# A transformer layer on eight cores: the second norm's scaling on another engine, its turn between two halves of the last contexts, modulation columns earlier

## The edit

- `second_scaled`: `x1 * rstd` of the second norm moves from VectorE to ScalarE, for both blocks.
- `contexts(3)` is issued in two halves, and `second_norm_turned(0)` stands between them. `up(0, 0)` is also cut: its fourth tile follows `output_projection(1)`.
- `columns(1)`, the last products of modulation columns, moves from behind `last_norm_turned(0)` to ahead of `second_norm_turned(1)`. `keep_warm` there runs 4 and 5 products in place of 7 and 1, in other places.
- `h2_hi` of block 1 is written from PSUM, beside `h2`, in place of being copied from `h2`.
- The first products of the experts go by `kt`; `routed(1)` stands between their high and their low half.
- `chunk_low(2)`, `chunk_high(2, 1, 2)`, `chunk_high(4)` and GpSimd's `chunk_low(3)` change their places in the lists.

The diff, cut to its core:

```diff
-IDLE, IDLE_STEPS = (2, 3, 3, 3), (3, 7, 1, 0)
+IDLE, IDLE_STEPS = (2, 3, 3), (3, 4, 5)
...
             inverse_root(3, 1, 1, 2)
+            pool.wait_ge(xhat2_done, NB)
             chunk_low(3)
...
+            def second_scaled(b):
+                act.wait_ge(x1_done, b + 1)
+                act.wait_ge(rstd_ready[2], b + 1)
+                nc.scalar.activation(n2_tok[:, b], x1[:, b], ACT.Identity, scale=rstd[:, 2, b:b + 1]).then_inc(n2_done, 1)
...
+            second_scaled(0)
             second_norm_copied(0)
             nc.scalar.preload_act_table(ACT.Silu)
             for b in range(NB):
                 if b:
+                    second_scaled(b)
                     second_norm_copied(b)
+                    chunk_high(2, 1, 2)
...
-                if b == 0:
-                    chunk_high(2, 1, 2)
             chunk_high(3)
-            chunk_high(4)
...
-            for b in range(NB):
-                if b:
-                    act.wait_ge(xt_ready, 2)
-                    nc.scalar.activation(h2[:, 0, P:T], bank[:, X_T[1][0], 0:P], ACT.Identity,
-                                         scale=mod_cols[:, 0:1], bias=mod_cols[:, KT:KT + 1]).then_inc(h2_done[1], 1)
-                act.wait_ge(h2_done[b], KT)
-                tokens = slice(b * P, (b + 1) * P)
-                nc.scalar.copy(h2_hi[:, :, tokens], h2[:, :, tokens]).then_inc(h2_hi_done, 1)
+            act.wait_ge(h2_done[0], KT)
+            nc.scalar.copy(h2_hi[:, :, 0:P], h2[:, :, 0:P]).then_inc(h2_hi_done, 1)
+            chunk_high(4)
+            for kt in range(KT):
+                act.wait_ge(xt_ready, 2 + kt)
+                if kt:
+                    act.wait_ge(h2_done[1], 1)
+                nc.scalar.activation(h2_hi[:, kt, P:T], bank[:, X_T[1][kt], kt * P:(kt + 1) * P], ACT.Identity,
+                                     scale=mod_cols[:, kt:kt + 1], bias=mod_cols[:, KT + kt:KT + kt + 1])\
+                    .then_inc(h2_late_hi, 1)
...
-            def second_scaled(b):
-                dve.wait_ge(rstd_ready[2], b + 1)
-                nc.vector.tensor_scalar(n2_tok[:, b], x1[:, b], rstd[:, 2, b:b + 1], None, ALU.mult).then_inc(n2_done, 1)
...
                     second_norm(0)
-                    second_scaled(0)
...
+            second_norm(1)
+            hidden_tiles(0, 0)
+            hidden_tiles(0, 1)
             dve.wait_ge(cols_ready, 1)
             nc.vector.tensor_scalar(mod_cols[:, 0:KT], bank[:, MOD_COLS[0], 0:KT], 1.0, None, ALU.add).then_inc(cols_copied, 1)
-            hidden_tiles(0, 0)
-            second_norm(1)
-            second_scaled(1)
-            hidden_tiles(0, 1)
+            dve.wait_ge(cols_ready, 2)
+            nc.vector.tensor_copy(mod_cols[:, KT:2 * KT], bank[:, MOD_COLS[1], 0:KT]).then_inc(cols_copied, 1)
+            third_norm(0)
             chunk_low(2)
-            third_norm(0)
             hidden_tiles(1, 0)
             third_scaled(0)
             hidden_tiles(1, 1)
 
             def last_norm():
-                dve.wait_ge(xt_ready, 3)
-                nc.vector.tensor_scalar(h2[:, 1, P:T], bank[:, X_T[1][1], P:2 * P], mod_cols[:, 1:2],
-                                        mod_cols[:, KT + 1:KT + 2], ALU.mult, ALU.add).then_inc(h2_done[1], 1)
+
+                for kt, taken in ((1, 0), (0, 1)):
+                    dve.wait_ge(xt_ready, 3)
+                    dve.wait_ge(cols_copied, 2)
+                    if taken:
+                        dve.wait_ge(h2_late_hi, 1)
+                    nc.vector.tensor_scalar(h2[:, kt, P:T], bank[:, X_T[1][kt], kt * P:(kt + 1) * P], mod_cols[:, kt:kt + 1],
+                                            mod_cols[:, KT + kt:KT + kt + 1], ALU.mult, ALU.add).then_inc(h2_done[1], 1)
...
             third_norm(1)
-            dve.wait_ge(cols_ready, 2)
-            nc.vector.tensor_copy(mod_cols[:, KT:2 * KT], bank[:, MOD_COLS[1], 0:KT]).then_inc(cols_copied, 1)
-            dve.wait_ge(cols_copied, 2)
+            last_norm_low(0)
             third_scaled(1)
             last_norm()
-            last_norm_low(0)
             last_norm_low(1)
...
             columns(0)
+            contexts(3, (0,))
             second_norm_turned(0)
-            contexts(3)
-
+            contexts(3, (1,))
...
-            up(0, 0)
+            up(0, 0, range(3))
             output_projection(1)
+            up(0, 0, (3,))
             up(0, 1)
             mlp_down(0, (0, 1))
+            columns(1)
             second_norm_turned(1)
             mlp_down(0, (2, 3))
             up(1, 0)
...
             last_norm_turned(0)
-            columns(1)
             keep_warm(IDLE[1], IDLE_STEPS[1])
-            last_norm_turned(1)
-
             pe.wait_ge(x2_done, 1)
             routed(0)
             keep_warm(IDLE[2], IDLE_STEPS[2])
-            routed(1)
-            keep_warm(IDLE[3], IDLE_STEPS[3])
+            last_norm_turned(1)
...
-            pe.wait_ge(h2_hi_done, NB)
-            for low in range(2):
-                if low:
-                    pe.wait_ge(h2_lo_done, NB)
+            pe.wait_ge(h2_hi_done, 1)
+            for kt in range(KT):
+                pe.wait_ge(h2_late_hi, kt + 1)
                 for i, name in enumerate(("ag", "au")):
-                    wh, wl = hi_lo(name)
-                    for kt in range(KT):
-                        for w, moving in ((wh, h2_lo),) if low else ((wl, h2_hi), (wh, h2_hi)):
-                            last = matmul(bank[:, LORA_A, i * T:(i + 1) * T], w[:, kt * ER:(kt + 1) * ER], moving[:, kt],
-                                          start=w is wl and i == kt == 0, stop=low == 1 and kt == KT - 1,
-                                          skip_group_check=True)
+                    wh, wl = [w[:, kt * ER:(kt + 1) * ER] for w in hi_lo(name)]
+                    to = bank[:, LORA_A, i * T:(i + 1) * T]
+                    matmul(to, wl, h2_hi[:, kt], start=i == kt == 0, stop=False, skip_group_check=True)
+                    matmul(to, wh, h2_hi[:, kt], start=False, stop=False, skip_group_check=True)
+            routed(1)
+            pe.wait_ge(h2_lo_done, NB)
+            for kt in range(KT):
+                for i, name in enumerate(("ag", "au")):
+                    wh, _ = hi_lo(name)
+                    last = matmul(bank[:, LORA_A, i * T:(i + 1) * T], wh[:, kt * ER:(kt + 1) * ER], h2_lo[:, kt],
+                                  start=False, stop=kt == KT - 1, skip_group_check=True)
             last.then_inc(a_ready, 1)
```

More of the change, by code:

```diff
@@ L260, in adaln_program @@
         late_q_copied, late_hi_done = signal("late_q_copied"), signal("late_hi_done")
-        cosines_done = signal("cosines_done")
+        cosines_done, h2_late_hi = signal("cosines_done"), signal("h2_late_hi")
         s2_ready, exp_done, pv_done = signal("s2_ready"), signal("exp_done"), signal("pv_done")
@@ L800, in last_norm @@
             def last_norm():
-                dve.wait_ge(xt_ready, 3)
-                nc.vector.tensor_scalar(h2[:, 1, P:T], bank[:, X_T[1][1], P:2 * P], mod_cols[:, 1:2],
-                                        mod_cols[:, KT + 1:KT + 2], ALU.mult, ALU.add).then_inc(h2_done[1], 1)
-            def last_norm_low(b):
-                dve.wait_ge(h2_hi_done, b + 1)
+                for kt, taken in ((1, 0), (0, 1)):
[5 more added lines that the diff above has]
+                                            mod_cols[:, KT + kt:KT + kt + 1], ALU.mult, ALU.add).then_inc(h2_done[1], 1)
+            def last_norm_low(b):
+                if b:
+                    dve.wait_ge(h2_done[1], KT)
+                    dve.wait_ge(h2_late_hi, KT)
+                else:
+                    dve.wait_ge(h2_hi_done, 1)
                 tokens = slice(b * P, (b + 1) * P)
@@ L1058, in shifted_scores, with contexts @@
                 last.then_inc(s2_ready, 1)
-            def contexts(u):
+            def contexts(u, pairs=range(PAIRS)):
                 if u:
@@ L1064, in contexts @@
                 pe.wait_ge(exp_done, 2 * u + 2)
-                for k in range(PAIRS):
+                for k in pairs:
                     for x in range(2):
@@ L1078, in contexts @@
                                               skip_group_check=True)
-                last.then_inc(pv_done, 1)
+                if k == PAIRS - 1:
+                    last.then_inc(pv_done, 1)
             def queries_stacked(u, freed, count):
@@ L1164, in _, with up @@
             columns(0)
+            contexts(3, (0,))
             second_norm_turned(0)
-            contexts(3)
-            def up(b, i):
+            contexts(3, (1,))
+            def up(b, i, tiles=range(4)):
                 pe.wait_ge(up_loaded, 16)
                 pe.wait_ge(n2_copied, KT * (b + 1))
-                for part in range(2):
-                    for m in (2 * i, 2 * i + 1):
-                        first = part * INTER + m * P
-                        for kt in range(KT):
[L1175 to L1178, removed]
+                for at in tiles:
```

(6 more changed lines are left out.)

## What the kernel has to compute

```python
sa, ca, ga, sb, cb, gb = modulation columns of silu(c) @ wmod   # gates bounded away from 0
h = layernorm(x) * (1 + ca) + sa
x = x + ga * block(h)          # block: rmsnorm, attention (32 heads of 8, 4 causal blocks),
                               # residual, rmsnorm, up, silu(gate) * value, down, residual
h = layernorm(x) * (1 + cb) + sb
x = x + gb * experts(h)        # gated MLP (DFF 704), 8 experts by LoRA of rank 16,
                               # router: softmax of h @ Wr.T, the best 2 are taken
```

## The kernel as it stood

| | |
|---|---|
| time, median of 3 runs | 102.01 us (101.64 to 102.2) |
| time of the profiled execution | 101.56 us |
| its span, slowest core (core 2) | 99.8 us |
| spans of cores 0 to 7 | 99.5, 97.4, 99.8, 99.5, 98.2, 98.3, 99.0, 98.2 us |
| mean granted clock of cores 0 to 7 | 0.983, 1.000, 0.983, 0.983, 0.990, 1.000, 0.983, 1.000 |
| busy: PE, DVE, ACT, POOL | 92%, 69%, 53%, 42% |

### One profiled run, no edit

How to read it: one execution, slowest core, us unless ns; L and a number is a source line. 1 busy time by engine, 2 the same in 40 slices (tenths; PEclk the granted TensorE clock), 3 DMA queues, 4 the chain that set the end, 5 groups by cost and what they waited for, 6 DMA issues and landing times.

```text
span 99.8 us, 2309 instructions; the slowest of 8 cores (97.4 to 99.8 us)
## 1 busy us (share of the span) xinstructions
PE 91.9 (92%) x900; PEld 79.1 (79%) x900; DVE 68.8 (69%) x163; ACT 53.1 (53%) x103; POOL 42.1 (42%) x72
## 2 busy tenths in 40 slices
PE   4995999989999999997999899999999999999970
PEld 4993788666948678876998697999899999998840
DVE  1463929699586599673336963679979789599740
ACT  5330322668899989355313317588147985567200
POOL 1092020998599579619904991399100000000000
PEclk9999999999999999998599999999999999999999
DMA  1669999999995000000000000000000000000003
GB/s 44 217 112 351 320 248 305 318 351 311 315 322 197 2 10 0 7 3 3 0 0 0 0 7 0 0 0 0 7 0 0 0 0 0 7 0 0 3 0 105
DMA packets 3467, 8.90 MB, mean 89 GB/s; under 512 B 640, under 2 KB 1280, under 8 KB 3328
## 3 DMA queue, kind: packets, MB, share of 16 engines
q1 hardware_dynamic: 3456, 8.75, 28.1%
HBM read 8.49 MB, written 0.26 MB: 88 GB/s over the span
## 4 chain that ended last, share of the span: by engine, by line
PE 67%; DVE 15%; DMA 7%; issue 3%; ACT 2%; SPq 1%; POOL 1%; DVEq 0%
PE bank L1077 7%; DMA wm_a<-in_wmod_a 7%; PE bank L1227 7%; PE bank L1176 6%; PE bank L1228 6%; PE bank L1229 6%; PE bank L928 4%; PE bank L1019 4%; PE bank L1034 3%; PE bank L1001 3%; PE bank L970 3%; PE bank L1057 2%; PE bank L1184 2%; PE bank L948 2%; DVE n_tok L742 2%
## 5 line engine op out<-in xcount | busy, mean ns | idle before, releaser
L335 POOL TENSOR_TENSOR w_lo<-w_raw,w_hi 128x128 fp32r<-128x128 f32 x38 | 18.1, 516 | 1.8 <-ACT w_hi L417 1.8
L928 PE MATMUL bank<-ones_wide 128*128 128x128 f32 x70 | 11.4, 321 | 1.5 <-DVE ones_wide L621 1.5
L326 POOL TENSOR_TENSOR rstd<-var_eps,minus_half 128x1 f32<-128x1 f32 (+1 forms) x6 | 3.6, 606 | 19.7 <-DVE var_eps L609 11.7
L928 PEld LDWEIGHTS bank<-ones_wide 128*128 128x128 f32 x70 | 10.4, 230 | 1.8 <-DVE ones_wide L621 1.5
L706 DVE TENSOR_REDUCE q_st_t<-bank 128x8 fp32r<-128x1024 f32 x8 | 9.4, 1213 | 0.4 <-PE bank L1034 0.4
L553 ACT ACTIVATE v_wide<-bank 128x256 f32<-128x256 f32 (+1 forms) x18 | 6.8, 382 | 4.6 <-PE bank L1229 4.4
L560 ACT CAST k_split<-v_wide 128x256 fp32r<-128x256 f32 (+1 forms) x18 | 7.3, 406 | 3.5 <-DVE v_wide L863 3.4
L863 DVE TENSOR_TENSOR v_wide<-v_wide,bank 128x256 f32<-128x256 f32 (+1 forms) x18 | 7.4, 418 | 2.4 <-ACT v_wide L553 1.4
L1176 PEld LDWEIGHTS bank<-n_t,w_up 128*128 128x128 f32 x64 | 8.1, 204 | 0.3 <-issue 0.2
L1176 PE MATMUL bank<-n_t,w_up 128*128 128x128 f32 x64 | 8.3, 288 | 0.0
L469 ACT ACTIVATE prob<-bank 128x768 f32<-128x768 f32 x8 | 6.4, 813 | 3.4 <-PE bank L1057 3.3
(11 more groups left out here) (169 smaller groups left out, 251.6 us busy)
## 6 DMA issues: line engine op xcount, KB each, us to landing
w_raw<-in_wsplit SPq DMA_DIRECT2D x2, 768.0 KB, 15.5
w_up<-in_wup SPq DMA_DIRECT2D x1, 1024.0 KB, 15.1
w_raw<-in_wsplit SPq DMA_DIRECT2D x1, 896.0 KB, 11.1
w_raw<-in_wsplit SPq DMA_DIRECT2D x1, 736.0 KB, 17.1
wm_a<-in_wmod_a SPq DMA_DIRECT2D x2, 256.0 KB, 5.3
wm_b<-in_wmod_b SPq DMA_DIRECT2D x2, 256.0 KB, 7.0
w_qk<-in_wqk SPq DMA_DIRECT2D x1, 512.0 KB, 7.9
wm_b<-in_wmod_b SPq DMA_DIRECT2D x1, 512.0 KB, 10.0
```

The costliest lines, as they stand in the source:

```text
L335: last = nc.gpsimd.tensor_tensor(w_lo[:, cols], w_raw[:, cols], w_hi[:, cols].bitcast(F32), ALU.subtract)
L928: matmul(bank[:, where, 0:P], idle, idle, start=True, stop=True)
```

## On the chip

The kernel needs nearly the same time, 0.48% less.

The changed kernel takes 101.25 us (median of 20 runs, 100.72 to 101.99), the kernel before 101.65 us (20 runs). The ratio is 0.9952, 95% interval 0.9933 to 0.9971: faster by half a per cent, 0.4 to 0.5 us, where 1.6 us were forecast. The forecast was counted from the 102.01 us of three runs; counted from the 101.65 us of twenty, it promised 1.25 us.

The account below looks back on a forecast made before the run. TensorE was taken to set the time, the slowest core paying for a fallen clock. Undisturbed cores' 97.4 to 98.3 us plus 0.2 plus 1.8 gave 99.4 to 100.3; allowing for remaining falls, 100.4 us, range 99.5 to 102.1.

Parts of the forecast that it names:

- the end of the stage: After the last norm's scaling: routing product behind eight matmuls, tokens' first half second on VectorE, logits some 0.4 us later.
- The cause of the gain: First wait for the second norm's scaled tokens, 0.7 us: removing it also removes the clock's fall on four of eight cores.
- The level of an undisturbed kernel: Slowest core resembles the undisturbed ones, 97.4 to 98.3 us, plus 0.2 and 1.8 us: 99.4 to 100.3 us.
- The two waits and the column products: At the second norm, 1.1 us of waits removed, 0.95 us of products put on the path: about 0.2 us gained.
- the two nearly cancel: Over the stage at full clock, 0.2 us gained at the second norm against 0.4 us lost through later logits.
- The half subtraction done sooner: At the stage's end, the subtraction of low halves, 1.16 us for two, is half done before the last scaling.
- the two delays that it named: Second block's routing product behind eight matmuls and its tokens' first half second on VectorE: logits some 0.4 us later.

Follow-up runs that it names:

- both edits: The changed kernel with three warm steps in place of five and the second routing product between the contraction halves of the high products: 100.95 us, ratio 0.9904.

## Review

### Why the prediction was wrong

The forecast was 100.4 us with a range of 99.5 to 102.1 and a gain of 1.6 us; the measured time of 101.25 us lies in the range, but the gain is 0.4 to 0.5 us, under a third of what was forecast. Of the 1.6 us, 0.36 were never there: the kernel before took 102.01 us in the three runs that the forecast started from, and 101.65 us over twenty. The rest, 0.85 us, was in the main lost at the end of the stage. Point by point:

**The cause of the gain was right.** The prediction said that the idle wait ahead of the last contexts lets the granted clock fall, and that the slowest core pays for it. In the profiled run of before, four of eight cores fell from 2.4 to 1.2 GHz there (granted clock 0.50 on core 2 in 48 to 50 us): the last sum ahead of the last norm (`x2` of block 1) started 30.36 to 30.61 us after the first context product on them, 29.01 on the others. In 13 runs of before 54 of 104 cores ended with a mean clock below 0.985, and the slowest core was always one of them; in 20 runs of the changed kernel none of 160 did. (In ten later runs of it 15 of 80 did, 14 of them on the second die; no trace shows where in the kernel these fell.) Three useless products put into that wait of the kernel before, with nothing else changed, gave 100.32 us (ratio 0.9893) and no fallen core in 5 runs. That agrees with the Trainium skill, page "TensorE: Matmul & The Clock Gate", section "What's actually happening", by which a monitor sets the clock ratio by how busy the array has been recently.

**The level of an undisturbed kernel was right.** It was put at 99.4 to 100.3 us; the filled wait alone took 100.32 us, at the upper end, and the change with its end put back 100.09 us.

**The two waits and the column products were sized nearly right.** The prediction had 1.1 us of waits removed against 0.95 us of column products, 0.2 us gained at full clock. `x2` of block 1 came 0.09 us sooner (28.92 against 29.01 us), and the last scaling 0.15 us sooner.

**The step that failed is the end of the stage.** The prediction said that the logits (the router's outputs, from which VectorE works out each token's two experts, the picks) come some 0.4 us later, and that with the 0.2 us gained "the two nearly cancel". The logits came 0.84 us later (34.28 against 33.44 us after the first context product). The transpose of the picks, at which TensorE waits for VectorE, came 0.42 us later on six cores and 0.75 us on two, and the last sum of the output 0.67 us later on the six and 1.0 us on the two. Over all runs the cores' median span is 98.9 us, 1.1 us above that of the undisturbed cores of before. That is the main cause of the measured outcome: the change wins 1.55 us on the cores whose clock fell, and its new end gives about 1 us back on every core. With that end put back, and the second norm, the split contexts and the early columns kept, the kernel took 100.09 us, ratio 0.9863.

From the start of the last scaling to the logits 1.0 us are lost, of which the 0.15 us gained further up pay a part. They are made of four parts, three that cost and one that gains:

- The warm products were not in the sum. Five of them, 1.2 us in the chain, stand between the first routing product and the turn of the last norm's second block, and outlast the scaling that the turn waits for: 0.33 us more. With three in place of five the turn came 0.38 us sooner and the logits 0.32 us; the time was 100.78 us, which by itself is not told from the changed kernel's.
- Both halves of `h2` (`h` in the traces) on VectorE, 0.89 us in one go where each engine had one of 0.41 to 0.46: 0.42 us more until both are ready. The prediction named it.
- The routing product behind eight matmuls, which the prediction also named: it let 0.70 us pass after its operand was ready, before 0.14, so 0.56 us more. Between the contraction halves in place of after them it let 0.15 us pass, the logits came 0.47 us sooner, and the time was 100.59 us.
- The half subtraction done sooner gained 0.31 us. Before, the routing product was done 0.28 us before VectorE had finished its two subtractions and came to the logits; after, the logits followed it at once.

So the 0.4 us of the prediction stood for 1.0 us: the two delays that it named came to 0.98 us and the subtraction gave 0.31 back, which leaves 0.67, and the 0.33 of the warm products was missing. With the warm products cut to three and the routing product moved up, the logits came at 33.48 us, 0.04 behind before.

**Behind the logits** the prediction had nothing, and two effects of opposite sign stand there. VectorE's chain to the picks was 0.44 us shorter on six cores, as two of its instructions took 0.25 and 0.17 us in place of 0.45 and 0.42; on two cores a third took 0.6 in place of 0.28 us, and it was only 0.1 us shorter. That the 0.84 us of the logits did not all reach the picks is therefore luck. From the picks' transpose to the last sum of the output the new end then costs 0.25 us (26.69 against 26.44 us), in every kernel with the new end and in neither of the two without it. Which of its edits does this stays open.

### What to carry to other kernels

On a metric of the slowest core, look at each core's granted clock over many runs before summing waits: a wait of 0.7 us cost 1.55 us on half of the cores, and three idle products cured it as well as a rearrangement of the whole stage did. Warm products put ahead of an operand's arrival are work on the path as soon as that operand comes sooner than they end, so they have to be counted again with every change upstream. A small product that starts a long chain on another engine belongs ahead of the large ones that nobody waits for yet.

### What the runs showed of the hardware

- The clock fell after 1 us of one-column products and 0.7 us of wait, on about half of the cores (54 of 104) of identical programs. With the wait cut to 0.15 us (changed kernel, core 0: column products from 44.08 to 45.08, the first context product at 45.24) none of 160 had a mean below 0.985 in the 20 runs. The length of a wait alone does not decide it: the changed kernel's core 0 waits 0.77 us ahead of the picks' turn, after products of 256 columns, and its granted clock stays at 1.00 in every stretch of 2 us from 68 to 76 us.
- GpSimd's inverse root of 128x1 takes 0.55 us, but 1.93 us while VectorE subtracts 1472 columns with both operands in SBUF, here in the changed kernel's core 0:

```profile
56.10 1.68 DVE L730 TENSOR_TENSOR w_lo<-w_raw,w_hi 128x1472 fp32r<-128x1472 f32 x1
56.26 1.93 POOL L326 TENSOR_TENSOR rstd<-var_eps,minus_half 128x1 f32<-128x1 f32 x1 [0.43 <-DVE var_eps L610]
```

  The Trainium skill, page "GPSIMD Engine Reference", section "1. Specifications", has GpSimd share VectorE's SBUF interface and contend with VectorE instructions of two SBUF inputs; the trace agrees. It cost nothing here: the scaling that it feeds starts at 58.22, and its turn is due only at 60.51.
- Some small VectorE instructions change in length with GpSimd's twelve subtractions beside them. `pick`, a comparison of 16 columns, took 0.41 to 0.43 us on every core of the kernels in which GpSimd was still at them (before, the filled wait, the end put back, the routing product sooner, both edits), and 0.17 to 0.18 us on every core where GpSimd had ended (the changed kernel, both times, and the one with fewer warm products). `rank_eq`, a comparison of 128 columns, took 0.28 us on core 1 of the changed kernel and 0.62 us on core 0, both with GpSimd running; the picks' turn starts at 37.95 on the former and at 38.30 on the latter. That the two engines meet at SBUF is likely, but no run took GpSimd's subtractions out of the way.
